# Graph attention scores: set-up work placed between projection blocks, and picked scores laid out by head, then block

### What does this kernel compute?

```python
N, E, H, C, D_IN = 3125, 50000, 4, 256, 1024
xp = (layernorm(x) @ W).reshape(N, H, C)
a_src = jnp.einsum('nhc,hc->nh', xp, att_src)
a_dst = jnp.einsum('nhc,hc->nh', xp, att_dst)
src = jnp.concatenate([edge_index[0], loops])      # loops = arange(N)
dst = jnp.concatenate([edge_index[1], loops])
e = jax.nn.leaky_relu(a_src[src] + a_dst[dst], 0.2)
m = segment_max(e, dst)
ee = jnp.exp(e - m[dst])
alpha = ee / segment_sum(ee, dst)[dst]
out = segment_sum(xp[src] * alpha[:, :, None], dst).reshape(N, H * C) + bias
x = x + relu(out)
x = x + experts(layernorm(x))     # 8 experts, 781 tokens each
```

### Which lines change?

The split of the sources into low and high, the transposes of the low part, its store, the first of the seven spread loads, the mask `high` (in four quarters, now bf16) and the zero fill (now made by ScalarE, a quarter as wide and stored four times) are made inside `stage_nodes`, between its blocks 14 and 23; the other extras between blocks are placed anew to make room (four instead of three lines of `befores` at a time, the paths at blocks 16 to 19). The table, the product of the picks and their mask are laid out as head, then block, so that the sum over blocks runs along neighbouring elements. The number of batches and their work stay.

```diff
@@ -278,6 +278,11 @@
...
 HALF_NB = (NB + 1) // 2
+BATCH = 4
+RING = 7
+PIECE = EC // RING
+QC = EC // 4
+ZERO = 2 * H * EC // 4
 def stage_nodes(nc, g, x, att_src, att_dst, bias):
@@ -299,12 +304,26 @@
...
         bias_w = piece(D)
-        lines = [g.raw.rearrange("p k n -> p (k n)")[:, 0:LG * EC].rearrange("p (b n) -> p b n", b=LG),
-                 piece((NB - LG) * EC).rearrange("p (b n) -> p b n", b=NB - LG)]
-        wide = piece(HALF_NB * P)
+        rawf = g.raw.rearrange("p k n -> p (k n)")
+        more, wide = piece((NB - LG) * EC), piece(HALF_NB * P)
+        lines = [rawf[:, 0:LG * EC].rearrange("p (b n) -> p b n", b=LG), more.rearrange("p (b n) -> p b n", b=NB - LG)]
         below = wide.rearrange("p (b n) -> p b n", b=HALF_NB)
-        passed = wide[:, 0:PATH * (NB - 1)].rearrange("p (i k) -> p i k", k=NB - 1)
         product, junk = [piece(C) for _ in range(H)], piece(EC)
+        spot = [0]
+        def old_line(cols, d=F32):
+            spot[0] += cols
+            assert spot[0] <= KT * D
+            return rawf[:, spot[0] - cols:spot[0]].bitcast(d)
+        g.high = old_line(EC * NB // 2, BF16).rearrange("p (n b) -> p n b", b=NB)
+        passed = old_line(PATH * (NB - 1)).rearrange("p (i k) -> p i k", k=NB - 1)
+        zeros = old_line(ZERO)
+        part_i = old_line(EC, I32)
+        low_t = old_line(2 * P, BF16).rearrange("p (t e) -> p t e", t=4)
+        src_lo = junk
+        g.spread0 = g.flat[:, g.used[0] - EC - H * C - HALF_NB * P - (NB - LG) * EC:][:, 0:PIECE * P // 2].bitcast(BF16).rearrange(
+            "p (n e) -> p n e", e=P)
         xh = [sb(f"x_high{i}", [P, D], F32R) for i in range(2)]
...
@@ -324,18 +343,23 @@
...
         cnt_ps = ps("cnt_ps", [P, NB - 1])
+        lps = ps("low_ps", [P, 4, P])
         ROWS_AT = {3: (0, HALF_NB), 4: (HALF_NB, NB)}
-        BEFORES = {8 + n: (3 * n, 3 * n + 3) for n in range(8)}
-        STARTS_AT, CNT_AT, ENDS_AT = 16, 18, 22
-        PATHS = {19: 0, 20: PATH, 21: 2 * PATH, 23: 3 * PATH}
-        dst_i = piece(EC + 2).bitcast(I32)
+        BEFORES = {8 + n: (4 * n, 4 * n + 4) for n in range(6)}
+        STARTS_AT, CNT_AT, LOW_AT, ITEMS_AT = 14, 15, 17, 20
+        PATHS = {16: 0, 17: PATH, 18: 2 * PATH, 19: 3 * PATH}
+        HIGHS = {20: 0, 21: QC, 22: 2 * QC, 23: 3 * QC}
+        edge_row = piece(EC + 2)
+        dst_i, src_hi = edge_row.bitcast(I32), edge_row[:, 0:EC]
         dst_s = g.dst_s.tensor
...
@@ -370,8 +394,20 @@
...
                         sp.dma_start(after[:], g.starts[1:NP + 1].rearrange("(b p) -> p b", p=P), allow_slow_non_contiguous=True).then_inc(after_in, 16)
+                        sp.wait_ge(zero_done, 1)
+                        for n in range(4):
+                            sp.dma_start(g.laid.rearrange("(p n) r -> p (n r)", p=P)[:, n * ZERO:(n + 1) * ZERO], zeros).then_inc(zero_out, 16)
+                    if b == LOW_AT + 2:
+                        sp.wait_ge(lt_copied, 1)
+                        sp.dma_start(g.low.rearrange("(t c) p -> c t p", t=4), low_t[0:QC, :, :]).then_inc(low_out, 16)
+                    if b == LOW_AT + 4:
+                        sp.wait_ge(low_out, 16)
+                        sp.dma_start(g.spread0.rearrange("p n e -> p (n e)"), g.low[0:PIECE, :].rearrange("c p -> (c p)").unsqueeze(0)
+                                     .broadcast_to([P, PIECE * P])).then_inc(spread_in, 16)
                 for b in range(NB - XR, NB):
                     store(b)
+                sp.wait_ge(zero_out, 16 * 4)
+                sp.wait_ge(spread_in, 16)
                 sp.wait_ge(xp_out[0], 16 * ((NB + 1) // 2))
...
@@ -491,6 +527,17 @@
...
                     own.link(v.tensor_copy(g.start_i[:], start[:]))
+                def sources():
+                    own.link(v.tensor_scalar(part_i, g.src_i[:], P - 1, None, ALU.bitwise_and))
+                    v.tensor_copy(src_lo, part_i).then_inc(src_lo_done, 1)
+                    dve.wait_ge(src_lo_done, 1)
+                    own.link(v.tensor_scalar(part_i, g.src_i[:], P.bit_length() - 1, None, ALU.logical_shift_right))
+                    own.link(v.tensor_copy(src_hi, part_i))
+                def highs(a):
+                    v.tensor_tensor(g.high[:, a:a + QC, :], src_hi[:, a:a + QC].unsqueeze(2).broadcast_to([P, QC, NB]),
+                                    g.iota[:, 0:NB].unsqueeze(1).broadcast_to([P, QC, NB]), ALU.is_equal).then_inc(high_done_, 1)
                 for b in range(NB):
...
@@ -503,14 +550,22 @@
...
                         befores(NB - 1, NB)
+                        v.engine_nop().then_inc(lines_read, 1)
                         starts()
...
                         steps_at()
+                        sources()
                     if b in PATHS:
                         path(PATHS[b])
-                    if b == ENDS_AT:
+                    if b == LOW_AT:
+                        dve.wait_ge(lt_done, 1)
+                        v.tensor_copy(low_t[0:QC, :, :], lps[0:QC, :, :]).then_inc(lt_copied, 1)
+                    if b == ITEMS_AT:
+                        items()
+                    if b in HIGHS:
+                        highs(HIGHS[b])
+                    if b == ITEMS_AT + 1:
                         ends()
-                items()
                 low(NB - 1)
...
@@ -536,6 +591,9 @@
...
                         deviation(b + 1)
+                    if b == STARTS_AT:
+                        act.wait_ge(lines_read, NB + 1)
+                        nc.scalar.activation(zeros, g.iota[:, 0:ZERO], ACT.Copy, scale=0.0).then_inc(zero_done, 1)
             @block.tensor
...
@@ -574,11 +632,11 @@
...
                         block_starts()
-BATCH = 4
-RING = 7
-PIECE = EC // RING
+                    if b == LOW_AT - 2:
+                        pe.wait_ge(src_lo_done, 1)
+                        for t in range(4):
+                            m = nc.tensor.transpose(lps[0:QC, t, :], src_lo[:, t * QC:(t + 1) * QC], g.ident[:])
+                        m.then_inc(lt_done, 1)
 def stage_scores(nc, g):
@@ -587,68 +645,47 @@
-    flat = g.big[:].rearrange("p b d -> p (b d)")
-    used = [0]
-    def piece(cols, d=F32):
-        used[0] += cols
-        assert used[0] <= NB * D
-        return flat[:, used[0] - cols:used[0]].bitcast(d)
     with ExitStack() as ctx:
...
         ps = lambda n, s: ctx.enter_context(nc.psum_tensor(n, s, F32))
-        low_t = sb("low_t", [PIECE * 2, 4, P], BF16)
-        spread = [sb(f"spread{i}", [P, PIECE, P], BF16) for i in range(3)]
-        part = [sb(f"table{i}", [P, NB, H], BF16) for i in range(3)]
-        rest = sb("table_rest", [P, NB, H])
+        spread = [g.spread0] + [sb(f"spread{i}", [P, PIECE, P], BF16)[:] for i in range(1, 3)]
+        part = [sb(f"table{i}", [P, H, NB], BF16) for i in range(3)]
+        rest = sb("table_rest", [P, H, NB])
         hot = [sb(f"low_hot{i}", [P, BATCH, P], BF16) for i in range(2)]
-        high = piece(EC * NB).rearrange("p (n b) -> p n b", b=NB)
-        picked = [piece(BATCH * H * NB).rearrange("p (n b h) -> p n b h", b=NB, h=H) for _ in range(2)]
-        zeros = piece(EC * 2 * H).rearrange("p (n r) -> p n r", r=2 * H)
+        high = g.high
+        picked = [sb(f"picked{i}", [P, BATCH, H, NB]) for i in range(2)]
         row2 = sb("fill_row2", [2 * H, 2, P])
...
         pick_ps = [ps(f"pick_ps{i}", [P, BATCH, NB * H]) for i in range(2)]
-        lps = ps("low_ps", [PIECE * 2, 4, P])
         tps = ps("fill_rows", [2 * H, 2, P])
         cps = ps("fill_cols", [P, 2 * H])
-        part_i = sb("address_part", [P, EC], I32)
-        src_lo, src_hi = sb("src_lo", [P, EC]), sb("src_hi", [P, EC])
-        QC = EC // 4
         STEPS = PIECE // BATCH
...
             def _(sp):
-                sp.wait_ge(zero_done, 1)
-                sp.dma_start(g.laid.rearrange("(p n) r -> p n r", p=P), zeros).then_inc(zero_out, 16)
-                sp.wait_ge(lt_copied, 1)
-                sp.dma_start(g.low.rearrange("(t c) p -> c t p", t=4), low_t[0:QC, :, :]).then_inc(low_out, 16)
-                sp.wait_ge(low_out, 16)
-                for r in range(RING):
+                for r in range(1, RING):
                     if r >= 3:
...
                         sp.dma_start(g.edge_d[:], g.laid.rearrange("(p n) r -> p n r", p=P)).then_inc(laid_in, 16)
-                    sp.dma_start(spread[r % 3][:].rearrange("p n e -> p (n e)"),
+                    sp.dma_start(spread[r % 3].rearrange("p n e -> p (n e)"),
                                  g.low[r * PIECE:(r + 1) * PIECE, :].rearrange("c p -> (c p)").unsqueeze(0)
...
             def _(pool):
-                pool.wait_ge(zero_out, 16)
                 for b in range(NB):
...
@@ -658,23 +695,12 @@
...
                 own = Links(dve, own_dve)
-                v.memset(zeros, 0.0).then_inc(zero_done, 1)
-                own.link(v.tensor_scalar(part_i[:], g.src_i[:], P - 1, None, ALU.bitwise_and))
-                v.tensor_copy(src_lo[:], part_i[:]).then_inc(src_lo_done, 1)
```

(50 more changed lines are left out.)

### What does the profiler show before the change?

How to read it: one execution, slowest core, us unless ns; L and a number is a source line. 1 busy time by engine, 2 the same in 40 slices (tenths; PEclk the granted TensorE clock), 3 DMA queues, 4 the chain that set the end, 5 groups by cost and what they waited for, 6 DMA issues and landing times. The chain is left out here.

```text
span 2457.2 us, 37622 instructions
## 1 busy us (share of the span) xinstructions
PE 2042.8 (83%) x10755; PEld 1753.4 (71%) x10755; DVE 1381.4 (56%) x2793; ACT 858.2 (35%) x2237; POOL 685.9 (28%) x895
## 2 busy tenths in 40 slices
PE   3999967720999999999999996950489999999997
PEld 3888856620787887788877776950378898889886
DVE  5777879996444444444444448958744343444341
ACT  2111100032566666666666556720032221222220
POOL 0400022001455555555555540000012222322221
PEclk9999975555999999999999995555579999999999
DMA  4522232102788888888888878850145545554443
GB/s 177 168 87 70 98 144 94 53 0 99 262 279 267 275 279 279 264 280 280 272 273 270 265 250 301 300 220 20 42 165 122 130 131 138 140 120 137 124 87 52
DMA packets 156680, 430.91 MB, mean 175 GB/s; under 512 B 51684, under 2 KB 52580, under 8 KB 155200
## 3 DMA queue, kind: packets, MB, share of 16 engines
q0 software_dynamic: 80096, 287.03, 38.5%
q1 hardware_dynamic: 76080, 141.33, 16.4%
q10 hardware_dynamic: 432, 1.57, 0.2%
HBM read 359.13 MB, written 70.74 MB: 175 GB/s over the span
## 5 line engine op out<-in xcount | busy, mean ns | idle before, releaser
L1007 PE MATMUL msg<-rows,hot 128*128 128x256 f32 x3520 | 807.2, 386 | 111.1 <-DMA rows<-xp_rows,rec 97.4
L1007 PEld LDWEIGHTS msg<-rows,hot 128*128 128x128 f32 x3520 | 652.7, 190 | 202.1 <-issue 113.6
L963 ACT ACTIVATE hot<-one,rec 128x128 f32<-128x128 bf16 x1760 | 537.7, 388 | 352.9 <-DVE one L977 352.9
L986 DVE TENSOR_TENSOR big<-big,msg 128x1024 f32 x220 | 268.7, 1221 | 468.3 <-PE side L1010 468.3
L950 POOL DMA_INDIRECT rows<-xp_rows,rec x440 | 416.7, 947 | 168.2 <-issue 159.4
L102 POOL TENSOR_TENSOR gate<-gate 1x1 f32<-1x1 f32 x284 | 52.9, 186 | 697.8 <-DVE e_out L1575 364.1
L1575 DVE TENSOR_SCALAR e_out<-e_op,e_pr 128x1024 f32<-128x1024 f32 (+1 forms) x56 | 71.8, 1282 | 196.6 <-PE e_op L1636 196.6
L756 PE MATMUL pick_ps<-table,low_hot 128*128 128x100 bf16 x1176 | 115.4, 284 | 48.5 <-DVE low_hot L682 48.5
L756 PEld LDWEIGHTS pick_ps<-table,low_hot 128*128 128x128 bf16 x1176 | 94.4, 140 | 69.7 <-issue 45.0
L1636 PE MATMUL e_op<-w_high,e_hidden_high 128*128 128x512 f32 (+1 forms) x448 | 126.5, 404 | 7.6 <-DVE e_hidden_low L1559 7.6
L1600 ACT CAST e_x_high<-e_tp 128x512 fp32r<-128x512 f32 (+1 forms) x112 | 55.4, 535 | 220.7 <-PE e_tp L1628 220.7
(11 more groups left out here) (281 smaller groups left out, 2839.1 us busy)
## 6 DMA issues: line engine op xcount, KB each, us to landing
w_raw<-in_L_ffn_w SPq DMA_DIRECT2D x32, 1024.0 KB, 6.6
xp_rows<-big SPq DMA_DIRECT2D x25, 512.0 KB, 2.9
r_xn<-xp_rows SPq DMA_DIRECT2D x25, 512.0 KB, 5.9
spread<-low_addresses SPq DMA_DIRECT2D x7, 1792.0 KB, 6.6
big<-in_x SPq DMA_DIRECT2D x24, 512.0 KB, 5.5
r_x<-in_x SPq DMA_DIRECT2D x24, 512.0 KB, 4.8
xn_rows<-r_xn SPq DMA_DIRECT2D x24, 512.0 KB, 3.2
out_rows<-big SPq DMA_DIRECT2D x1, 12288.0 KB
```

Of the source, the lines that this page charges most:

```text
L963: ins = nc.scalar.activation(hot[q % HB][:, k, h, :], one[q % HB][:, k, :], ACT.Copy, scale=rec[q][:, k, h:h + 1])
L986: nc.vector.tensor_tensor(at, at, msg[q % 2][:], ALU.add).then_inc(added, 1)
L1007: nc.tensor.matmul(msg[q % 2][:, h * C:(h + 1) * C], hot[q % HB][:, k, h, :], got[q][:, k, h * C:(h + 1) * C], start=(k == 0), stop=(k == ...
```

### How fast was the old version?

| | |
|---|---|
| median of 3 runs | 2463.45 us (2454.71 to 2463.59) |
| profiled execution, its span | 2459.18 us, 2457.2 us |
| busy over the span: PE, DVE, ACT, POOL | 2042.8, 1381.4, 858.2, 685.9 us |
| 260 to 320 us (projection): PE, DVE busy; granted clock | 60.00 (286 matmuls), 51.64 us; 1.00 |
| 345 to 500 us (scores): PE, DVE busy; granted clock | 107.64, 153.02 us; 0.50 |
| 500 to 560 us (end of scores, weights): PE, DVE busy | 11.43, 55.19 us |
| last matmul of the projection ends; last attention sum | 336.7; 340.8 us |
| 15 batches of the scores, from sum to sum | from 400.88 to 424.06 us, 23.18 us |
| the five operations that make the three-part table | from 348.13 to 349.38 us |
| `spread<-low_addresses`, 7 loads | 1792 KB each, 6.6 us to landing |

### What was expected?

The prediction took TensorE to bound the projection up to about 336 us and VectorE the scores stage from 343 us. Its terms, 15 + 24 - 2 = 37 us, taken from 2463.45 gave 2426 us, range 2413 to 2439.

### Faster or slower?

The edit saved 1.6% of the run time.

The kernel after the change took 2422.39 us as the median of 4 runs (2419.45 to 2425.88), the kernel before 2462.96 (2454.71 to 2463.59): a ratio of 0.9843, 95% interval 0.9819 to 0.9868. The profiled executions took 2419.45 and 2459.18 us, with spans of 2417.3 and 2457.2 us.

What follows compares the result with a forecast made beforehand.

Steps and rivals of the forecast that it cites:

- The set-up: Head of the scores stage: of 16.8 us before the first one-hot only the table stays, at 1.5 us, giving back 15 us.
- The sum's own length: Sum over blocks in each scores batch: a contiguous read of 400 elements takes 0.57 us instead of 0.86.
- The loop: 98 batches of the scores stage: each falls from 1.55 to an estimated 1.3 us, 24 us in all.
- The moved work: Between projection blocks on VectorE: 10.4 us of mask and 2.5 of address work nearly fit; 2 us off for TensorE stalls.
- The case for slower: Projection: fuller blocks starve TensorE, its clock falls to 0.50, four blocks take twice as long, 2473 us; slower by over 0.5%: 0.02.

### Why was the prediction right, and which term was mis-sized?

The forecast was 2426 us (2413 to 2439) and faster; 2422.39 was measured.

**The main cause of the gain is that VectorE, which held the scores stage before and waited for TensorE's products for only 1.2 of 153.8 us of its loop, has less to do there in two places.** Set-up that stood between the barrier and the first one-hot was moved into the projection: the first one-hot starts 15.7 us earlier. And the sum over blocks reads neighbouring elements instead of every fourth: 559 ns for 400 elements instead of 851, which made the loop of 98 batches 19.7 us shorter. With the old order put back into the changed kernel it took 2443.75 us, 21.4 more than 2422.39, and its messages started 15.6 us before those of the kernel before; with the new order alone in the kernel before it took 2440.50 us, 19.4 less than the 2459.94 of its own comparison, and they started 19.1 us earlier. The two add up to 34.7 us, against 35.0 for the whole change.

**The set-up: forecast 15 us, measured 16.0.** The prediction let the zero fill, the address parts, the mask and the first load leave, and kept only the table, at 1.5 us. From the last bias add to the first one-hot it takes 7.0 us instead of 23.0; the table takes 1.3 us of it. As the projection ends 0.3 us later, 15.7 us are left. A point it had not made: in the kernel before, the first spread load (the copy of low places to all partitions) ran behind the mask. With that load put back to the start of the stage, and the mask still in the projection, VectorE waited 5.3 us for it and the first one-hot started at 349.5 us instead of 344.1. The whole 15.7 us needed the load to move as well. In that run the one-hot came 6.7 us after the load's issue; in the kernel before the load was issued at 351.41 us, so by my estimate the data was there at about 358 us, and the mask taken away alone would have freed under 2 of its 10.4 us. No run tried this.

**The sum's own length: forecast 0.57 us, measured 0.56.** It came from the contiguous sums of other shapes. The step costs (851 - 559) / 400 = 0.73 ns an element. The Trainium skill, Vector Engine (DVE) Microarchitecture Reference, section "Measured stream behaviour on trn2", says that a port runs at full rate only on runs of at least two adjacent 4-byte words, and has 1.73 ns a column for a program one of whose sources hops 4 KiB at every element, against 1.05 with all contiguous. The trace agrees that such a read costs: 0.73 ns at a step of four words is near that difference of 0.68. In PSUM the same step cost the multiply nothing. In the kernel before with one thing changed, the multiply reading its picks at a step of four and writing them head, then block, it took 573 ns, against 572 and 574 with neighbouring picks; that kernel took 2439.78 us against 2459.28, the whole gain of the loop without turning the table. The kind of operation does not explain this alone: the subtraction that makes the table, a TENSOR_TENSOR like the multiply, reads the scores in SBUF at a step of eight after the change and took 332 ns for 100 elements instead of 264, 0.68 ns an element. But the cast beside it, with the same read, took 249 ns instead of 245, so a step in SBUF does not cost every operation.

**The loop: forecast 24 us, measured 19.7; this is the term that was mis-sized.** The prediction took a batch from 1.55 to 1.3 us; from the first sum to the last it went from 1.54 to 1.34. What it had too short is the turn through TensorE: it knew a start 0.4 us after the one-hot's and 1.18 us of matmuls, 1.58 us together. In the trace the multiply starts 1.82 us after the start of the one-hot that its products are made from: one-hot at 352.29, products from 352.76 to 353.94, multiply at 354.11. Between this one-hot and this multiply VectorE does the multiply and the sum of the batch before and the next one-hot, so one such turn and the way from a multiply to the next one-hot (352.83 to 353.80, 0.97 us) carry two batches: 1.82 + 0.97 = 2.79 us, 1.40 each. That is what the half-clock stretches show: sums at 351.81, 353.33 and 354.60, 1.40 us on average. In the kernel before, VectorE's own work between a one-hot and its multiply took longer than this turn (363.73 to 365.58 us, 1.85) and had just hidden it, so not all of the 0.29 us that the sum lost came through. With two of the three table parts multiplied, 8 matmuls in place of 12 and the third part of each score left out, a batch took 1.24 us at the same 0.50 clock, and the loop 124.0 us instead of 134.1: the turn through TensorE is what held back the rest.

**The clock in the loop was not foreseen.** TensorE stood at 0.50 (1.2 GHz) through the whole loop before. After the change, with gaps of mostly 0.17 to 0.30 us between its first batches where the kernel before had 0.29 to 0.53, it was granted both levels: 0.50 from 345 to 357 us, 0.84 on average from 384 to 395, and 0.51 again to 408. At 2.4 GHz 12 matmuls last 0.70 us instead of 1.18 and a batch falls to 1.22 to 1.28 us, so the loop's average is 1.37. I estimate that without these stretches 98 batches of 1.40 us would have taken 137 us instead of 134. The clock went with the order and not with the moved set-up: from 357 to 475 us it was 0.68 with the new order alone and 0.50 with the old order put back. That activity releases the throttle is what the Trainium skill says in TensorE: Matmul & The Clock Gate, under "What's actually happening". The trace agrees as far as it shows the clock rising after the shorter gaps, and staying at 0.50 in the run with 8 matmuls a batch, whose first batches had gaps of 0.29 to 0.51 us. That the gaps are the cause was not tried by itself.

**The moved work: 2 us taken off, 0.3 measured.** The blocks of the projection had room: from 80 to 320 us VectorE was busy for 200.6 us instead of 188.1, near the 12.9 us of work that the prediction moved there, and TensorE stayed busy for all 240. The last bias add starts at 337.05 us against 336.78. The case for slower (TensorE starved, its clock at 0.50 in four blocks) did not arise; the clock was 1.00 from 80 to 320 us.

**The sum of terms.** 16.0 for the set-up, 19.7 for the loop, less 0.3 in the projection and 0.4 between the loop and the messages, is 35.0, and the messages do start 35.0 us earlier, where the forecast had 37. That the two are so near is in part luck: the loop was put 4.3 us too high, the set-up 1.0 and the moved work 1.7 us too low. The profiled executions differ by 39.7 us; the other 5 lie within the messages, 860.7 us from first to last matmul before and 855.7 after. They follow no part of the change: the messages took 854.2 us with the old order put back, 864.5 with the new order alone, 868.2 with the multiply turning it, 864.7 with the load put back and 867.0 with two parts, with the same instructions in all. What makes them differ was not tried. The measured 40.6 us holds such a difference too: against the medians of 2459.94 and 2459.28 us that the kernel before reached beside the other runs, the kernel after is 37.6 and 36.9 us faster.

### What carries over to other kernels?

When one engine bounds a stage, a shorter operation gives its full saving only while the turn through the other engine still fits behind the work that is left. The turn is the time from the start of the request (the one-hot here) to the start of the operation that reads the answer (the multiply); it was 1.82 us here, 0.24 more than the start and the busy time of the other engine gave. Read it off the timeline before multiplying a saving by the number of batches. Set-up at the head of a stage moved almost for free here, because it went into a stretch bound by another engine, and the transfer hidden behind it had to move along. For a reduction across a step, try letting the operation that reads PSUM do the turning, and keep the SBUF read of the reduction on neighbouring elements.

### What did the runs show of the hardware that was not expected?

- A read at a step of four fp32 elements cost a VectorE sum from SBUF 0.73 ns an element (851 against 559 ns for 400), and a VectorE multiply from PSUM nothing (573 against 574 ns). At a step of eight in SBUF a subtraction of 100 elements took 332 ns instead of 264, and a cast to bf16 249 instead of 245.
- In the loop after the change TensorE's clock went between 1.2 and 2.4 GHz with the same batches going on: 0.50 from 345 to 357 us, 0.84 from 384 to 395 and 0.51 from 395 to 408, with 12 matmuls at 1.18 or 0.70 us. From 357 to 475 us it was 0.68 to 0.72 in all four kernels with the short sum and 12 matmuls a batch, and 0.50 in the kernel before, with the old order put back, and with 8 matmuls.
- The messages, gathered by indirect DMA, took 854 to 868 us in the traces of the seven kernels with the same instructions in this stage; these 14 us are over a third of the 40.6 that this change was measured to bring. The cause stays open.
